# Short LSTMs beside a bisection: where VectorE's products are placed, by three engine clocks instead of one fraction

**Trace summary.** The page is one execution under the profiler, slowest core; times in us unless marked ns, Lnnn a source line. Parts: engine busy times, 40 slices in busy tenths (PEclk is TensorE's granted clock), DMA queues, the critical chain, the costliest instruction groups (busy, mean ns, idle before and its releaser), DMA issues. The chain is left out here.

```text
span 2028.6 us, 28228 instructions
## 1 busy us (share of the span) xinstructions
PE 1764.9 (87%) x7005; PEld 1116.3 (55%) x7005; DVE 1323.0 (65%) x5422; ACT 930.3 (46%) x2523; POOL 318.0 (16%) x732
## 2 busy tenths in 40 slices
PE   4999999995675688899966999999999768999998
PEld 3777677773222244322354777777776554555554
DVE  3666665557888879787486888884155584444443
ACT  2673555542642343333211666666666632333332
POOL 1222222220000000000010333333333010100000
PEclk6555776665987899899966999999999876999999
DMA  5000000000000000000000000000000000000000
GB/s 171 1 1 1 1 1 1 1 1 0 0 0 0 0 1 0 0 0 1 10 32 0 1 0 0 0 0 0 0 1 1 1 1 0 11 11 21 10 10 21
DMA packets 14558, 16.04 MB, mean 8 GB/s; under 512 B 1780, under 2 KB 11768, under 8 KB 13816
## 3 DMA queue, kind: packets, MB, share of 16 engines
q1 hardware_dynamic: 14456, 14.95, 2.7%
HBM read 10.75 MB, written 4.19 MB: 7 GB/s over the span
## 5 line engine op out<-in xcount | busy, mean ns | idle before, releaser
L1320 PE MATMUL psum<-wide,Wih 128*128 128x512 f32 (+1 forms) x504 | 323.4, 759 | 119.8 <-DVE win_o L1374 61.5
L1593 PEld LDWEIGHTS psum<-Whh,hT 128*128 128x128 f32 x2048 | 248.3, 192 | 61.7 <-issue 55.4
L1593 PE MATMUL psum<-Whh,hT 128*128 128x128 f32 x2048 | 249.3, 275 | 0.0
L1576 PE MATMUL psum<-wide,Wih 128*128 (+1 forms) x516 | 242.7, 593 | 1.1 <-PEq L1500 1.1
L1320 PEld LDWEIGHTS psum<-wide,Wih 128*128 128x128 f32 x504 | 103.3, 209 | 249.2 <-issue 100.6
L1624 ACT ACTIVATE scaled<-psum,weight 128x128 f32<-128x128 f32 x512 | 145.9, 369 | 125.4 <-PE psum L1593 125.4
L1645 POOL TENSOR_TENSOR total<-total,scaled 128x512 f32<-128x512 f32 x112 | 142.7, 1274 | 245.2 <-ACT scaled L1624 245.2
L233 PE MATMUL psum<-tab 128*128 128x256 f32 x312 | 170.7, 649 | 0.0
L1610 ACT ACTIVATE hT<-psum,b 128x512 f32<-128x512 f32 x258 | 167.5, 695 | 6.9 <-PE psum L1576 5.8
L1323 PE MATMUL psum<-win_o,Whh 128*128 128x512 f32 (+1 forms) x288 | 137.5, 560 | 0.0
L1772 PEld LDWEIGHTS psum<-lstm_state,lstm_V 128*128 128x128 f32 x768 | 99.4, 196 | 68.6 <-DVE lstm_state L1844 55.4
(11 more groups left out here) (545 smaller groups left out, 3234.7 us busy)
## 6 DMA issues: line engine op xcount, KB each, us to landing
out<-x SPq DMA_DIRECT2D x16, 256.0 KB, 3.4
tab<-in_tables SPq DMA_DIRECT2D x1, 1378.5 KB, 6.0
Wih<-in_Wih SPq DMA_DIRECT2D x1, 1024.0 KB, 5.5
Whh<-in_Whh SPq DMA_DIRECT2D x1, 1024.0 KB, 7.6
Wih<-in_W SPq DMA_DIRECT2D x1, 1024.0 KB, 6.1
Whh<-in_W SPq DMA_DIRECT2D x1, 1024.0 KB, 8.1
L_gnn_Wg<-in_L_gnn_Wg SPq DMA_DIRECT2D x2, 64.0 KB, 5.2
L_gnn_W<-in_L_gnn_W SPq DMA_DIRECT2D x2, 64.0 KB, 3.2
```

The lines of the kernel that those rows point to most:

```text
L1320: mm = T.matmul(bank[4 * j + gate][:, 0:cols], wih[:, w], at(p, batches, count, i * 2 + j, s), start=True, stop=s == 0)
L1576: T.matmul(bank[2 * (n % 2) + c][:, :], prm["W1"][:, e * HIDDEN + c * N:e * HIDDEN + (c + 1) * N], xnT[:, bass.ds(g, 1), :].rearrange("p a ...
L1593: mm = T.matmul(bank[4 + e % 2][:, at], hT[e % 2][c][:, at], prm["W2"][:, w:w + DIM], start=c == 0, stop=c == 1)
```

**Timings so far.**

| | us |
|---|---|
| median of 3 runs | 2025.95 (2018.52 to 2028.94) |
| the profiled execution, its own time | 2030.38 |
| its span in the profile | 2028.6 |
| mean granted TensorE clock, share of full speed | 0.839 |
| PE (TensorE) busy over the span | 1764.9 (87%) |
| DVE (VectorE) busy | 1323.0 (65%) |
| ACT (ScalarE) busy | 930.3 (46%) |
| last bisection instruction (L558) starts at | 1010.90 |

**Computes.**

```python
for p in range(1, MAX_SKIP + 1):
    nw = Tv // p
    wins = h[:, :nw * p, :].reshape(Bv * nw, p, Hd)
    last = _lstm_last(Wih[p - 1], Whh[p - 1], bih[p - 1], bhh[p - 1], wins)
    idx = jnp.arange(nw) * p + (p - 1)
    h = h.at[:, idx, :].set(last.reshape(Bv, nw, Hd))
# one step of _lstm_last
g = x_t @ Wih.T + h @ Whh.T + bias
i, f, gg, o = jnp.split(g, 4, axis=-1)
c = sigmoid(f) * c + sigmoid(i) * tanh(gg)
h = sigmoid(o) * tanh(c)
```

```python
L_norm = d_inv_sqrt[:, None] * (jnp.diag(deg) - A) * d_inv_sqrt[None, :]
_, U = jnp.linalg.eigh(L_norm)
```

**Change tried.** The old placement by one fraction goes. In its place the builder keeps three clocks, of VectorE ("v"), TensorE ("pe") and ScalarE ("act"). Every bisection instruction advances "v" by a duration of its own, and after each, all LSTM products are placed whose gates or tanh are due by the other two clocks. The instructions and their operands stay the same; the two `sem_inc` per LSTM that free the hidden states move to the start of the block.

```diff
-        ROW, OTHER = 0.52, 0.31
-        whole = PASSES * (HALF * ROW + (44 + 2 * BSEG + 2 * (BSEG - 2)) * OTHER) + 14.0
-        spent = [0.0]
-        def tick(us):
-            spent[0] += us
-            beside_until.run(spent[0] / whole)
-        def o(instruction):
+        def o(instruction, us=0.25):
             c(instruction)
-            tick(OTHER)
+            beside_until.tick(us)
...
-                    tick(ROW)
+                    beside_until.tick(0.57)
...
-        beside_until.run(2.0)
+        beside_until.rest()
...
-                        done += (8 if s else 3) * cols / GW * MATMUL
-                        yield done + SIGMOIDS, (p, i, s)
...
-    MATMUL, SIGMOIDS, TANH, LASTS = 1.2, 3.0, 4.0, 410.0
+    HAND = 0.12
...
+        MATMUL, FILL = (lambda cols: 0.06 + 0.0018 * cols), 0.25
+        EVICT, MULTIPLY = (lambda cols: 0.29 + 0.00083 * cols), (lambda cols: 0.2 + 0.00104 * cols)
+        now = {"v": 0.0, "pe": 0.0, "act": 0.0}
+        hidden, evicted, celled, tallied = {}, {}, {}, []
+        for p in range(1, MAX_SKIP + 1):
+            v.sem_inc(sem[p]["hidden"], 2)
...
+        def gates_due(p, i, s, j, cols):
+            at = now["pe"]
+            if s:
+                at = max(at, hidden[p, i, s - 1, j] + HAND)
+            elif i:
+                at = max(at, evicted[p, i - 1, j] + HAND)
+            elif p > 1:
+                at = max(at, hidden["last"] + HAND)
+            for n, gate in enumerate(gates_of(s)):
+                at += MATMUL(cols) * (2 if s else 1)
+                now["act"] = max(now["act"], at + FILL + HAND) + EVICT(cols)
+                if gate == gates_of(s)[-2]:
+                    ready = now["act"]
+            now["pe"], evicted[p, i, j] = at, now["act"]
+            return ready + HAND
+        def state_due(p, i, s, j, cols):
+            now["act"] = max(now["act"], celled[j] + HAND) + EVICT(cols)
+            return now["act"] + HAND
         def serve():
-            due[:] = [x for x in [next(steps, None)] if x is not None]
-        def run(fraction):
-            while due and due[0][0] <= fraction * LASTS and (not bound or due[0][1] < bound[0]):
+            what, p, i, s, j, cols = pending[0]
+            now["v"] = max(now["v"], due[0])
+            if what == "gates":
+                now["v"] += MULTIPLY(cols) * (3 if s else 1)
+                celled[j] = now["v"]
+            else:
+                now["v"] += MULTIPLY(cols)
+                hidden[p, i, s, j] = hidden["last"] = now["v"]
+            pending[:] = [x for x in [next(steps, None)] if x is not None]
+            due.clear()
...
+        def bounded():
+            return not tallied and tuple(pending[0][1:4]) >= (2, 1, 1)
+        def tick(us):
+            now["v"] += us
+            while pending and not bounded() and ready_to_go():
                 serve()
...
+        def go_on():
+            tallied.append(now["v"])
+            now["pe"] = max(now["pe"], now["v"] - 1.0)
```

More of the change, by code:

```diff
@@ L483, in eigenvalues @@
             V.tensor_tensor(coef[:, :, 1, 1:2, :], bc(bis_d[:, :, 1:2], HALF, 1), gl(0, HALF, 1), ALU.subtract)
-            o(V.tensor_tensor(coef[:, :, 1, 2:3, :], bc(bis_d[:, :, 2:3], HALF, 1), gl(1, HALF, 1), ALU.subtract))
-            o(V.tensor_tensor(coef[:, 0:32, 1, 3:4, :], bc(bis_d[:, 0:32, 3:4], 32, 1), gl(2, 32, 1), ALU.subtract))
-            o(V.tensor_tensor(coef[:, 32:64, 1, 3:4, :], bc(bis_d[:, 32:64, 3:4], 32, 1), gl(3, 32, 1), ALU.subtract))
+            o(V.tensor_tensor(coef[:, :, 1, 2:3, :], bc(bis_d[:, :, 2:3], HALF, 1), gl(1, HALF, 1), ALU.subtract),
+              3.7)
+            o(V.tensor_tensor(coef[:, 0:32, 1, 3:4, :], bc(bis_d[:, 0:32, 3:4], 32, 1), gl(2, 32, 1), ALU.subtract), 0.7)
+            o(V.tensor_tensor(coef[:, 32:64, 1, 3:4, :], bc(bis_d[:, 32:64, 3:4], 32, 1), gl(3, 32, 1), ALU.subtract), 0.7)
             for seg in range(BSEG):
@@ L498, in eigenvalues @@
                     o(V.tensor_tensor(mag[:, 0, :], mag[:, 0, :], mag[:, 1, :], ALU.max))
-                    o(V.reciprocal(mag[:, 1, :], mag[:, 0, :]))
+                    o(V.reciprocal(mag[:, 1, :], mag[:, 0, :]), 0.6)
                     o(V.tensor_tensor(P[:, seg + 1, 0:2, :], P[:, seg, SEGLEN:SEGLEN + 2, :],
@@ L519, in eigenvalues @@
                 lanes = slice(half * M // 2, (half + 1) * M // 2)
-                o(V.tensor_scalar(neg[:], P[:, :, :, lanes], 0.0, None, ALU.is_lt))
-                o(V.tensor_tensor(chg[:], neg[:, :, 2:SEGLEN + 2, :], neg[:, :, 1:SEGLEN + 1, :], ALU.not_equal))
+                o(V.tensor_scalar(neg[:], P[:, :, :, lanes], 0.0, None, ALU.is_lt), 1.4)
+                o(V.tensor_tensor(chg[:], neg[:, :, 2:SEGLEN + 2, :], neg[:, :, 1:SEGLEN + 1, :], ALU.not_equal), 1.25)
                 for n in (8, 4, 2):
-                    o(V.tensor_tensor(chg[:, :, 0:n, :], chg[:, :, 0:n, :], chg[:, :, n:2 * n, :], ALU.add))
+                    o(V.tensor_tensor(chg[:, :, 0:n, :], chg[:, :, 0:n, :], chg[:, :, n:2 * n, :], ALU.add), 0.1 + 0.075 * n)
                 o(V.tensor_tensor(cnt[:].rearrange("p l s g -> p g (l s)")[:, :, lanes],
-                                  chg[:, :, 0, :], chg[:, :, 1, :], ALU.add))
+                                  chg[:, :, 0, :], chg[:, :, 1, :], ALU.add), 0.4)
             o(V.tensor_reduce(csum[:], cnt[:], ROW_AXIS, ALU.add))
@@ L536, in eigenvalues @@
                     o(V.tensor_tensor(below[:, 0:n, :], c4[:, lv, :].unsqueeze(1).to_broadcast([N, n, S_]),
-                                      tb("kth")[:, 0:n].unsqueeze(2).to_broadcast([N, n, S_]), ALU.is_le))
-                    o(V.tensor_reduce(tally[:, OFF[lv]:OFF[lv] + n], below[:, 0:n, :], ROW_AXIS, ALU.add))
+                                      tb("kth")[:, 0:n].unsqueeze(2).to_broadcast([N, n, S_]), ALU.is_le), 0.15 + n / 60)
+                    o(V.tensor_reduce(tally[:, OFF[lv]:OFF[lv] + n], below[:, 0:n, :], ROW_AXIS, ALU.add), 0.15 + n / 60)
                     if lv:
@@ L1355, in products @@
     def products(v):
-        done = 0.0
         for p, batches, count, turns in plan:
@@ L1361, in products @@
             win = lambda t: t[:, 0:cols].rearrange("h (b w) -> h b w", b=batches)
-            yield done, (p, 0, 0)
-            v.sem_inc(sm["hidden"], 2)
             for i in range(turns):
@@ L1366, in products @@
                     for what, j in order(s):
+                        yield what, p, i, s, j, cols
                         vi, vf, vg, vo = (t[:, 0:cols] for t in act[j])
@@ L1369, in products @@
                         if what == "state":
-                            yield done + TANH, (p, i, s)
                             v.wait_ge(sm["tanh"], (i * 2) * p + s * 2 + j + 1)
@@ L1388, in products, with ready_to_go @@
                             V.tensor_tensor(c, vf, vg, ALU.add).then_inc(sm["cell"], 1)
-    MATMUL, SIGMOIDS, TANH, LASTS = 1.2, 3.0, 4.0, 410.0
-    Paced = namedtuple("Paced", "run all_before go_on")
+    Paced = namedtuple("Paced", "tick rest all_before go_on")
+    HAND = 0.12
     def until(v):
-        steps = products(v)
-        due = [next(steps)]
-        bound = [(2, 1, 1)]
-        def serve():
-            due[:] = [x for x in [next(steps, None)] if x is not None]
-        def run(fraction):
-            while due and due[0][0] <= fraction * LASTS and (not bound or due[0][1] < bound[0]):
+        MATMUL, FILL = (lambda cols: 0.06 + 0.0018 * cols), 0.25
[4 more added lines that the diff above has]
+            v.sem_inc(sem[p]["hidden"], 2)
+        steps = products(v)
+        pending = [next(steps)]
+        due = []
+        def gates_due(p, i, s, j, cols):
[16 more added lines that the diff above has]
+            return now["act"] + HAND
+        def serve():
+            what, p, i, s, j, cols = pending[0]
[8 more added lines that the diff above has]
+            due.clear()
+        def ready_to_go():
+            what, *key = pending[0]
+            if not due:
+                due.append((gates_due if what == "gates" else state_due)(*key))
+            return due[0] <= now["v"]
+        def bounded():
[3 more added lines that the diff above has]
+            while pending and not bounded() and ready_to_go():
@@ L1405, in run, with forced @@
                 serve()
-        def all_before():
-            while due[0][1] < (2, 1, 0):
+        def forced(until_key):
+            while pending and (until_key is None or tuple(pending[0][1:4]) < until_key):
+                ready_to_go()
                 serve()
-        return Paced(run, all_before, bound.clear)
+        def go_on():
+            tallied.append(now["v"])
+            now["pe"] = max(now["pe"], now["v"] - 1.0)
+        return Paced(tick, lambda: forced(None), lambda: forced((2, 1, 0)), go_on)
```

**Effect.** The kernel now needs 0.96% more time.

| | before | after |
|---|---|---|
| median | 2026.33 us (2018.52 to 2028.94, 4 runs) | 2045.88 us (2036.23 to 2053.55, 4 runs) |
| ratio after / before | | 1.0096, 95% interval 1.0070 to 1.0121 |
| span of the profiled execution | 2028.6 us | 2042.9 us |
| stage, from the first to the last bisection instruction | 512.8 us | 525.3 us |
| last LSTM product to last bisection instruction | 0.9 us | 51.3 us |

The kernel got slower by 19.5 us; the forecast was -2 us.

The account below looks back on a forecast made before the run. It took TensorE's and VectorE's waits in the bisection and LSTM stage as all that could move: 50 us gained, 48 us given back, change -2 us, 2024 us; 8 in 10 between 1998 and 2045 us.

Parts of the forecast that it names:

- The 50 us booked as gained: Bisection and LSTM stage: 50 us of TensorE's 81 us of waits for products that VectorE issued late are removed.
- about 48 us given back: End of the stage: bisection runs alone behind the last LSTM product with TensorE idle, costing about 48 us.
- The ten gaps of 2 to 3 us: Between each turn's first and second step, a real gap of 2 to 3 us stays, ten of them.
- 35.0 us in the row that the prediction read: VectorE's waits in the kernel before for gates not evicted yet, 35.0 us, much of it at the end.
- Bisection left alone behind the last LSTM product: End of the stage: some 45 to 50 us of bisection runs alone, where before the two ended together.
- the count by hand: Adding up the new clocks put the last LSTM product at about 410 of 460 planned us.
- The lag at p = 4: 48 two-product gates priced 1.96 us against 2.66 us: TensorE lags the plan by about 33 us, VectorE stands still.
- The idle 6.76 us of "each p = 4 cell": Kernel before, end of the stage: each p = 4 cell was said to keep VectorE idle 6.76 us.
- The way to slower that the prediction named: p = 4 lag and lower clocks stall VectorE over 60 us, as much bisection left: about 2045 us; slower 0.29.

Follow-up runs that it names:

- the second measurement: The changed kernel measured again, on one chip with the kernel whose tally product is a turn later: 2038.52 us, ratio 1.0060 to the kernel before.

**Why the prediction was wrong.**

The main cause of the outcome: VectorE runs the bisection and the LSTM products in program order and has 446 us of its own work in the stage, and the new placement made it stand still for 79.2 us instead of 66.5 us, waiting for gates and tanh that ScalarE had not yet written. The stage grew from 512.8 to 525.3 us. The avoidable waits came from two kinds of prices in the new clocks. A gate of two 512-column products counts 1.96 us on the TensorE clock and takes 2.66 us at p = 4; a gate of one product counts 0.98 us and takes 1.80 us there. With the measured prices for each p the stage fell to 476.0 us and the kernel took 1993.9 us instead of 2045.9 us (1996.9 us with p = 4 corrected alone). The ScalarE clock leaves out a table load of 1.28 us in each of the eight turns of p = 1; with it, too, the stage was 465.3 us and the kernel took 1974.2 us.

- **The 50 us booked as gained** were the step that failed. The prediction took TensorE's waits for late products, 81 us, as time on the path, and counted 50 us of them as gained, to be set against about 48 us given back behind the last LSTM product. The waits did go, to the size: 31.9 us were left, 49.3 us less. (The ten gaps of 2 to 3 us that the prediction left standing would be 20 to 30 us, so its own terms allow 51 to 61 us.) But TensorE got a new wait of 23.9 us before the tally's product (the one that it makes for the bisection after its first pass), the last LSTM product came only 37.9 us sooner (474.1 us instead of 511.9 us after the stage's start), and VectorE had bisection left then, so that TensorE waited 53.3 us for it. The two terms don't stand apart: whatever TensorE gains while VectorE has work left comes back as idle time at the end. With the tally's product one turn later the last LSTM product came another 18 us sooner, and the stage was only 2.8 us shorter. What had to be forecast was VectorE's waits, 35.0 us in the row that the prediction read and 66.5 us with the other lines.
- **Bisection left alone behind the last LSTM product** was forecast at 45 to 50 us and measured at 51.3 us, with TensorE idle for 53.3 us (48 us booked). The kernel before had 0.9 us. The clocks of the plan have the last product at 408 of 457 us; the count by hand had 410 of 460.
- **The lag at p = 4**, 48 gates at 0.7 us too little, 33 us, was the right mechanism: with the prices of p = 4 alone mended the stage was 44.2 us shorter. The 12 first-step gates there, 0.8 us too little each, another 10 us, were left out. The prediction used the lag to explain why bisection is left over. It is also a wait of VectorE's of its own: 45.1 us behind the last hidden state of p = 3. The kernel before had 40.2 us there, but 24.4 us of them came behind 974.6 us of the span, when of the bisection only the last instruction was left and there was little else to do.
- **The idle 6.76 us of "each p = 4 cell"** was a misreading of the kernel before: only its last three cells waited so long (6.76, 6.76 and 6.38 us), behind the end of the bisection.
- **What was missing** were small waits in the other stretches. From before to after the change VectorE's waits went from 8.9 to 14.1 us up to the tally (where the waits at p = 1, with the table loads, rose from 3.7 to 12.1 us), from 6.7 to 3.1 us in the rest of p = 2, from 10.7 to 17.1 us at p = 3 (a gate of two products counts 1.33 us and takes 1.47 us) and from 40.2 to 45.1 us at p = 4. No term of the sum stood for these changes, and together they are the growth.
- **TensorE's wait for the tally**, 23.9 us, was in no term either. In an account of TensorE it would have been the missing loss. It was tested: with that product a turn later the wait fell to 7.1 us, the idle time at the end rose to 68.6 us, and the time was the same in a direct comparison (2038.8 and 2038.5 us). It isn't the cause.
- **The range** ended at 2045 us, 1 us below the median. The way to slower that the prediction named, a stall at p = 4 with bisection left for the end, is the kind of thing that happened; its sizes were over 60 us for both, and 45.1 and 51.3 us were measured. That it named about 2045 us is in part luck, as the second measurement had 2038.5 us. Slower by over 0.5% had been given 0.29. Gain and loss were both taken from TensorE's waits and nearly cancelled, and the chances followed that account.
- Of the 19.5 us between the medians the stage explains 12.5 us. The rest wasn't seen again: measured once more, the difference was 12.2 us.

**What to carry to other kernels.**

Where two engines take turns at waiting, own work plus waits adds up to the stage for each of them, so the sum doesn't say whose waits are lost. Ask which engine still has independent work when the other is done: here VectorE worked on for 51 us behind the last LSTM product, so waits removed from TensorE were no gain, and the change in VectorE's waits was the change of the stage. When the order on an in-order engine is planned with a cost model, a price that is too low makes the engine stand still for work that isn't ready while independent work lies behind it in the program: here 0.7 to 0.8 us in a gate cost 44 us of the stage. So prices belong to each shape and access pattern, read as the distance between starts in a stretch where the engine runs without a gap, and fixed costs at the start of a loop's turns belong in the plan as well.

**What the runs showed of the hardware.**

A product's time depended on the step of its moving operand, the one that is streamed through TensorE. `wide` is read with a step of p floats. The starts in TensorE's timeline of the kernel after, at p = 2, p = 3 (336 columns) and p = 4:

```profile
621.28 1.06 PE L1312 MATMUL psum<-wide,Wih 128*128 128x512 f32 x2
622.18 1.02 PE L1315 MATMUL psum<-win_o,Whh 128*128 128x512 f32 x2
623.04 1.06 PE L1312 MATMUL psum<-wide,Wih 128*128 128x512 f32 x2
...
703.35 1.06 PE L1312 MATMUL psum<-wide,Wih 128*128 128x336 f32 x2
704.24 0.74 PE L1315 MATMUL psum<-win_o,Whh 128*128 128x336 f32 x2
704.82 1.06 PE L1312 MATMUL psum<-wide,Wih 128*128 128x336 f32 x2
...
841.03 1.96 PE L1312 MATMUL psum<-wide,Wih 128*128 128x512 f32 x2
842.81 1.04 PE L1315 MATMUL psum<-win_o,Whh 128*128 128x512 f32 x2
843.68 1.96 PE L1312 MATMUL psum<-wide,Wih 128*128 128x512 f32 x2
```

From start to start, the product on `wide` takes 0.90 us and the one on the contiguous `win_o` 0.86 us at p = 2; 0.89 and 0.58 us at p = 3; 1.78 and 0.87 us at p = 4. The granted clock around them (620 to 640, 700 to 720, 840 to 860 us) was 0.98, 1.00 and 1.00. At p = 1, where `wide` is read without a step, the same product took 0.86 us from start to start within a run of such products (granted clock 1.00 in 512 to 550 us). So a step of 2 floats was nearly free, one of 3 cost a factor of 1.5 and one of 4 a factor of 2. The Trainium skill, in "SBUF — State Buffer", section "Door 1: The DMA port swizzle", says that SBUF is read in lines of 16 bytes and that at least two accesses must hit each line for full bandwidth. By that rule a step of 2 floats (two hits in a line) is free and one of 4 (one hit) isn't, and the trace agrees. The same passage says that one can stride up to 4 floats for free; the trace has a factor of 2 at 4 floats, so here the measurement decides. No run changed the step alone.

ScalarE loaded its table anew in each of the eight turns of p = 1, between 496 and 550 us, 1.28 us each, although inside a turn its two functions, Sigmoid and Tanh, followed each other without a load. In the ten turns of p = 2 to 4, with the same two functions, no load came. The Trainium skill, "ScalarE: Activation LUTs", section "What ACT_TABLE_LOAD costs", has about 1283 ns for the load, and the trace agrees; it adds a drain of about 1380 ns, and the timeline shows none behind a load that starts at 512.81 us: the next activation starts 1.29 us later, at 514.10 us.

The durations of records overlap where products run back to back (1.96 + 1.04 us for a gate that takes 2.66 us), and the mean over all of them mixes the steps: the change's single price of 0.98 us lies between the 0.90 us at p = 2 and the 1.78 us at p = 4.
